# Self-attention of a Perceiver layer: early copy of the turned norm, P turned without duplicates, sums in 64-row matmuls, and a subtraction on VectorE for the output's low part

## What was changed

- VectorE copies the turned norm right behind the scores' subtraction, ahead of the rotation's addition.
- P holds only its high and low part, for two batch rows in each turned block: 8 transposes instead of 16 and one copy of ScalarE instead of two. V is laid in DRAM by part (two stores instead of one) and read back so that 64 rows (twice the 32 rows of V) stand for each batch row; the sums are 32 matmuls of 64 rows instead of 16 of 128.
- ScalarE writes the output's high part by batch pair, and VectorE subtracts it from PSUM for the low part. The negative identity and its matmuls are gone.
- ScalarE takes the weight pieces ahead of the copy of K. TensorE turns P ahead of the scores, does M0 and M1 in a row, and waits for all of the output before Wo.
- A constant of the weight stream gets another name.

```diff
         bank_t, bank_m = ps("a_turn", [P, 1024], F16), ps("a_proj", [P, 512])
-        bank_s, bank_o = ps("a_score", [P, UK, BT, S]), ps("a_sum", [P, BT, AG * S])
+        bank_s, bank_o = ps("a_score", [P, UK, 2, 2, S]), ps("a_sum", [P, UP * AG, 2 * S])
...
-        v_hl, v4 = two("a_vhl", [P, 2, UV], F16), two("a_v4", [P, BT, UV], F16)
+        v_hl, v4 = two("a_vhl", [P, 2, UV], F16), two("a_v4", [P, 2, 2, UV], F16)
...
-        p4, pT = two("a_p4", [P, UK * BT, PARTS, S], F16), two("a_pT", [P, UK, BT, AG * S], F16)
+        p4, pT = two("a_p4", [P, UK, 2, 2, 2, S], F16), two("a_pT", [P, UK, 2, AG * S], F16)
...
+        p_of = lambda u, l: p4[u % 2][:, :, :, :, l, :].rearrange("p k c y s -> p (k c y) s")
+        rows_y = lambda y: slice(2 * y * S, 2 * (y + 1) * S)
+        o_of = lambda u, l, y: oT[u % 2][:, l, :, :, 2 * y:2 * y + 2, :].rearrange("p n g c s -> p (n g) (c s)")
+
         def order_t(t, i):
             out = ["K", "Q0", "Q1"] if has(t) else [None] * 3
-            out += ["P0", "P1"] if has(t - 1) else [None] * 2
-            return out + (["X"] if later(t + 2) else [None])
+            out += ["P"] if has(t - 1) else [None]
+            return out + (["X"] if later(t + 2) else [None]) + [None]
...
-                    sp.dma_start(w["v_rows"][u % 2].rearrange("l b s n -> (b s) l n"), v_hl[u % 2][:]).then_inc(v_saved, 16)
-                    sp.wait_ge(v_saved, 16 * (u + 1))
-                    wait(sp, o_fill, UP * (u - 1))
-                    for r, part in enumerate((0, 0, 1, 1)):
-                        sp.dma_start(v4[u % 2][r * S:(r + 1) * S], w["v_rows"][u % 2, part].rearrange("b s n -> s b n")).then_inc(v_here, 16)
+                    for l in range(2):
+                        sp.dma_start(w["v_rows"][u % 2, :, :, l].rearrange("y c s n -> (y c) s n"), v_hl[u % 2][:, l]).then_inc(v_saved, 16)
+                    sp.wait_ge(v_saved, 2 * 16 * (u + 1))
+                    wait(sp, o_fill, u - 1)
+                    for r in range(PARTS):
+                        sp.dma_start(v4[u % 2][r * S:(r + 1) * S],
+                                     w["v_rows"][u % 2, r // 2].rearrange("c l s n -> s (c l) n")).then_inc(v_here, 16)
...
-                    pool.wait_ge(p_hi, 2 * u + 1)
-                    pool.tensor_tensor(p4[u % 2][:, :, 1, :], s_f[u % 2][:], p4[u % 2][:, :, 0, :], ALU.subtract).then_inc(p_lo, 1)
+                    pool.wait_ge(p_hi, u + 1)
+                    pool.tensor_tensor(p_of(u, 1), s_f[u % 2][:], p_of(u, 0), ALU.subtract).then_inc(p_lo, 1)
...
-                if has(t - 2):
-                    u = t - 2
-                    for n in range(UP):
-                        act.wait_ge(o_rest, UP * u + n + 1)
-                        act.activation(oT[u % 2][:, 1, n], bank_o[n][:].rearrange("p b (g s) -> p g b s", g=AG), ACT.Copy).then_inc(o_read, 1)
-
...
-                    for part in (0, 2):
-                        act.activation(p4[u % 2][:, :, part, :], s_f[u % 2][:], ACT.Copy).then_inc(p_hi, 1)
+                    act.activation(p_of(u, 0), s_f[u % 2][:], ACT.Copy).then_inc(p_hi, 1)
 
                 if has(t + 1):
                     read_q(t, 1)
+
+                for n in pieces.get(t, ()):
+
+                    stream.high(act, n)
+
                 if has(t):
                     u = t
                     wait(act, s_fill, u - 1)
                     read_turned(t, "K", kT[u % 2][:].rearrange("p n k m -> p (n k m)"))
 
-                if has(t - 1):
-                    u = t - 1
-                    act.wait_ge(p_lo, u + 1)
-                    act.activation(p4[u % 2][:, :, 3, :], p4[u % 2][:, :, 1, :], ACT.Copy).then_inc(p_lo2, 1)
-
-                for n in pieces.get(t, ()):
-
-                    stream.high(act, n)
-
...
-                    for n in range(2):
-                        read_turned(t, f"P{n}", pT[u % 2][:, 2 * n:2 * n + 2].rearrange("p k b n -> p (k b n)"))
+                    read_turned(t, "P", pT[u % 2][:].rearrange("p k c n -> p (k c n)"))
...
-                    for n in range(UP):
-                        act.wait_ge(o_fill, UP * u + n + 1)
-                        if has(u - 2):
-                            act.wait_ge(m_fill, projs.filled(u, 0, "W"))
-                        act.activation(oT[u % 2][:, 0, n], bank_o[n][:].rearrange("p b (g s) -> p g b s", g=AG), ACT.Copy).then_inc(o_hi, 1)
+                    act.wait_ge(o_fill, u + 1)
+                    if has(u - 2):
+                        act.wait_ge(m_fill, projs.filled(u, 0, "W"))
+                    for y in range(2):
+                        act.activation(o_of(u, 0, y), bank_o[y][:], ACT.Copy).then_inc(o_hi, 1)
...
                     dve.scalar_tensor_tensor(out=s_f[u % 2][:], in0=bank_s[u % 2][:].rearrange("p k c y s -> p (k c y) s"), scalar=AD ** -0.5,
                                              in1=s_max[:].unsqueeze(2).broadcast_to([P, UK * BT, S]),
                                              op0=ALU.mult, op1=ALU.subtract).then_inc(s_sub, 1)
+
+                if later(t + 2):
+                    dve.wait_ge(t_fill, turns.filled(t, 0, "X"))
+                    dve.tensor_copy(nT[:].rearrange("p l d n -> p (l d n)"), bank_t[turns.bank(t, 0, "X")][:, 0:2 * DK * P]).then_inc(t_read, 1)
...
                     dve.tensor_scalar(p_scl[:], p_inv[:], APS, None, ALU.mult).then_inc(p_invd, 1)
 
+                if has(t - 1):
+                    u = t - 1
+                    for y in range(2):
+                        dve.wait_ge(o_hi, 2 * u + y + 1)
+                        dve.tensor_tensor(o_of(u, 1, y), bank_o[y][:], o_of(u, 0, y), ALU.subtract).then_inc(o_read, 1)
+
                 if later(t + LN):
...
-                if later(t + 2):
-                    dve.wait_ge(t_fill, turns.filled(t, 0, "X"))
-                    dve.tensor_copy(nT[:].rearrange("p l d n -> p (l d n)"), bank_t[turns.bank(t, 0, "X")][:, 0:2 * DK * P]).then_inc(t_read, 1)
...
+            def sum_v(t):
 
                 u = t - 1
+                pe.wait_ge(t_read_act, turns.emptied(t, 0, "P"))
+                wait(pe, o_read, 2 * u)
+                for n in range(UP):
+                    for c in range(2):
+                        for e in range(2):
+                            k = 2 * n + e
+                            for l in range(2):
+                                for y in range(2):
+                                    out = bank_o[y][e * AD:(e + 1) * AD, n * AG:(n + 1) * AG, c * S:(c + 1) * S]
+                                    ins = pe.matmul(out, v4[u % 2][rows_y(y), c, l, k * AD:(k + 1) * AD], pT[u % 2][rows_y(y), k, c, :],
+                                                    start=(n == 0 and c == 0 and l == 0), stop=(l == 1), skip_group_check=True)
                 ins.then_inc(o_fill, 1)
 
-            def take_high(t, n):
-
-                u = t - 2
-                pe.wait_ge(o_hi, UP * u + n + 1)
-                if u == 0:
-                    pe.wait_ge(minus_set, 1)
-                pe.matmul(bank_o[n][:].rearrange("p b (g s) -> p g b s", g=AG), w["minus"][:], oT[u % 2][:, 0, n].rearrange("p g b s -> p g b s"),
-                          start=False, stop=True, skip_group_check=True).then_inc(o_rest, 1)
...
+            def turn_p(t):
+
+                turn(t, "P", [p4[(t - 1) % 2][:, k, c].rearrange("p y l s -> p (y l s)") for k in range(UK) for c in range(2)])
...
-                pe.wait_ge(o_read, UP * u + n + 1)
+                pe.wait_ge(o_read, 2 * (u + 1))
...
-                    project_qkv(t, 0)
-
-                if has(t - 2):
-                    take_high(t, 0)
-                    take_high(t, 1)
-
-                if has(t + 1):
-                    project_qkv(t, 1)
+                    for c in range(2):
+                        project_qkv(t, c)
...
                 if has(t):
                     turn_q(t, 1)
+
+                if has(t - 1):
+                    pe.wait_ge(p_lo, t)
+                    turn_p(t)
+
+                if has(t):
                     pe.wait_ge(t_read_act, turns.emptied(t, 0, "K"))
                     pe.wait_ge(t_read, turns.emptied(t, 0, "Q0"))
                     score(t, 0)
-
-                if has(t - 1):
-                    pe.wait_ge(p_lo2, t)
-                    turn_p(t, 0)
-
-                if has(t):
                     pe.wait_ge(t_read_act, turns.emptied(t, 0, "Q1"))
                     score(t, 1)
-
-                if has(t - 1):
-                    turn_p(t, 1)
```

More of the change, by code:

```diff
@@ L36 @@
 ENDS = XKV * XR + 2
-STREAM_ROWS = 10
-AFTER_CROSS = 6 + STREAM_ROWS
+stream_ROWS = 10
+AFTER_CROSS = 6 + stream_ROWS
 class BankCount:
@@ L302, in tile @@
                     if has(j):
-                        if j < STREAM_ROWS:
+                        if j < stream_ROWS:
                             stream.load(sp, 6 + j)
@@ L502, in tile @@
                         ins.then_inc(exp_done, 1)
-                    if has(j) and j < STREAM_ROWS:
+                    if has(j) and j < stream_ROWS:
```

(55 more changed lines are left out.)

## The computation

```python
q = apply_rope(x @ Wq.T + bq)          # x = layernorm(x), 32 heads
k = apply_rope(x @ Wk.T + bk)          # 8 heads
v = x @ Wv.T + bv
scores = einsum('bkgsd,bktd->bkgst', qg, k) * SCALE
scores = where(causal, scores, -inf)
a = softmax(scores, axis=-1)
o = einsum('bkgst,bktd->bkgsd', a, v)
return o @ Wo.T + bo
```

## Baseline

| | before |
|---|---|
| median of 3 runs | 553.97 us (553.13 to 554.14) |
| profiled execution | 553.21 us, span 551.5 us |
| PE busy | 428.9 us (78%) |
| DVE busy | 363.4 us (66%) |
| ACT busy | 306.0 us (55%) |
| POOL busy | 274.1 us (50%) |
| spans of the cores | 546.2 to 551.5 us |

### Its profile

One profiled execution on the slowest core, in us unless ns is written; L12 is line 12 of the kernel. 1 busy time (PEld: TensorE's weight loads), 2 busy tenths in 40 slices (PEclk: granted clock), 3 DMA queues, 4 the chain that ended last, 5 costly groups with the idle time before them and its releaser, 6 DMA issues. The chain is left out here.

```text
span 551.5 us, 8713 instructions; the slowest of 8 cores (546.2 to 551.5 us)
## 1 busy us (share of the span) xinstructions
PE 428.9 (78%) x3114; PEld 250.9 (45%) x3114; DVE 363.4 (66%) x680; ACT 306.0 (55%) x778; POOL 274.1 (50%) x252
## 2 busy tenths in 40 slices
PE   1574796879988799887996674697987977498994
PEld 0122353544655446544574542255554545254542
DVE  5567769878868886777746467787576763265222
ACT  3442567745757547665735305387685877325440
POOL 1283527945459456492613117667575572205430
PEclk9877899979999999998999689698897989779997
DMA  8723101111101001000000023122122110000001
GB/s 201 227 68 118 60 2 58 60 59 59 59 2 58 22 1 42 6 17 1 9 1 0 1 69 119 31 75 77 42 73 77 52 40 1 10 1 1 0 2 38
DMA packets 18552, 25.35 MB, mean 46 GB/s; under 512 B 2502, under 2 KB 13352, under 8 KB 18364
## 3 DMA queue, kind: packets, MB, share of 16 engines
q1 hardware_dynamic: 18508, 24.78, 15.2%
HBM read 22.97 MB, written 1.80 MB: 45 GB/s over the span
## 5 line engine op out<-in xcount | busy, mean ns | idle before, releaser
L781 PE MATMUL proj<-wkv_hl,c_hl 128*128 128x512 f16 x384 | 100.6, 402 | 25.6 <-DVE v_hl L556 17.1
L781 PEld LDWEIGHTS proj<-wkv_hl,c_hl 128*128 128x128 f16 x384 | 36.6, 101 | 66.5 <-issue 29.2
L378 POOL TENSOR_SCALAR k_ms<-k_ss 128x8 f32<-128x8 f32 x16 | 3.1, 196 | 93.7 <-ACT k_sq L430 93.4
L430 ACT ACTIVATE k_sq<-k_b 128x128 f16<-128x128 f32 x128 | 37.8, 303 | 10.5 <-DVE k_b L567 10.5
L1328 PE MATMUL a_proj<-a_wqkv,nT 128*128 128x512 f16 x144 | 41.5, 431 | 0.0
L441 ACT ACTIVATE late<-turn 128x512 f16<-128x512 f32 x32 | 17.7, 595 | 41.6 <-PE turn L773 41.2
L824 PE MATMUL score<-kT,qT 128*128 128x257 f16 x192 | 28.3, 285 | 13.7 <-DVE kT L562 9.1
L398 POOL TENSOR_TENSOR p_f<-p_f,p_scl 128x1028 f32<-128x1028 f32 x16 | 30.4, 1899 | 16.1 <-DVE p_scl L675 16.1
L1588 POOL TENSOR_TENSOR m_h<-m_hf,m_h 128x512 f16<-128x512 f32 (+1 forms) x18 | 21.2, 1192 | 34.2 <-ACT m_h L1617 34.1
L667 DVE TENSOR_TENSOR k_n<-k_b,k_r 128x1024 f32<-128x1024 f32 x16 | 32.0, 1998 | 8.8 <-POOL k_r L380 8.8
L661 DVE CUSTOM_DVE_ANT_0 s_n<-score,mask_all 128x257 f32<-128x257 f32 x64 | 24.9, 424 | 16.0 <-PE score L824 15.9
(11 more groups left out here) (251 smaller groups left out, 1136.6 us busy)
## 6 DMA issues: line engine op xcount, KB each, us to landing
c_in<-in_ctx SPq DMA_DIRECT2D x16, 256.0 KB, 2.7
w_stage<-in_a_Wqkv SPq DMA_DIRECT2D x6, 512.0 KB, 3.8
w_stage<-in_Wo SPq DMA_DIRECT2D x4, 512.0 KB, 4.1
w_stage<-in_a_Wo SPq DMA_DIRECT2D x4, 512.0 KB, 4.3
a_v<-v_rows SPq DMA_DIRECT2D x32, 64.0 KB, 2.0
w_stage<-in_Wq SPq DMA_DIRECT2D x3, 512.0 KB, 7.4
biases<-in_bq SPq DMA_DIRECT2D x1, 1024.0 KB, 13.3
v_rows<-a_vhl SPq DMA_DIRECT2D x8, 128.0 KB, 1.8
```

Of the source, the lines that this page charges most:

```text
L430: act.activation(k_sq[:, c, k * XD:(k + 1) * XD], k_b[:, c, k * XD:(k + 1) * XD], ACT.Square, accum_out=k_ss[:, c * XKV + k:c * XKV + k + ...
L781: ins = pe.matmul(out[0:a.shape[-1], 0:b.shape[-1]], a, b, start=(n == 0), stop=(n == len(terms) - 1))
```

## On the chip

The edit cost 2.4% of the run time.

| | after |
|---|---|
| median of 9 runs | 567.12 us (565.33 to 573.25) |
| kernel before, 10 runs beside them | 554.17 us |
| ratio after to before | 1.0244, 95% interval 1.0209 to 1.0279 |
| profiled execution | 570.63 us, span 568.9 us (core 7) |
| spans of the cores | 558.2 to 568.9 us |

The account below looks back on a forecast made before the run. TensorE was taken to set the pace, worst at tile ends. Idle 6.6, clock 7, other waits 2 and drain 1 make 16.6 us off; with 3.5 given back, about 13 us less: 541 us, range 534 to 548.

Parts of the forecast that it names:

- The early copy of the turned norm ends 2.2 us of idle time: At three tile ends, TensorE's projection waits less for VectorE's copy of the norm: idle 3 x 2.2 = 6.6 us.
- the clock's 7 us: From the first bias matmul to M1's end at three tile ends, less low clock: 2.5 to 3 x 2.5 = 7 us.
- TensorE's own work hardly moves: On TensorE, transposes (0.45 us) and negative-identity matmuls (0.53 us) go; 16 more sum matmuls cost at most 0.85 us.
- the rival that the 64-row matmuls take twice as long: In TensorE's sums, matmuls twice as long; with ScalarE's load waits, ends at 556 us; slower overall had chance 0.05.
- ScalarE loses five copies a unit: TensorE's waits for ScalarE's a_qT (0.2 to 1.3 us) shrink by 0.3 us for seven units, counted as 2 us.
- VectorE gains two subtractions of 0.69 us: On VectorE, two added subtractions, each as wide as that of the scores, 0.69 us.
- all that is given back is 3.5 us: VectorE's longer list delays weight pieces and first q copy, and GpSimd's q low part has 0.6 us slack: 3.5 us.
- the strongest way to the other side: 64-row matmuls twice as long and ScalarE waiting 2 us a unit for weight loads ahead of K: 556 us; slower 0.05.

## Review

### Why the forecast of 541 us was wrong, and what made the kernel slower

The main cause: in the in-order lists of ScalarE and VectorE, the change put work ahead of copies that TensorE was waiting for. Two such places are worth 10.7 us. With ScalarE's weight pieces (loads for the next stage) put back behind its copy of the turned K out of PSUM, and VectorE's norm put ahead of the two new subtractions for the output's low part, the changed kernel took 556.4 us instead of 567.1; with the pieces alone put back 561.5, with the norm alone 566.5, with the subtractions alone taken off VectorE 558.8. The early copy of the turned norm alone, in the kernel before, took 548.6 us, so the rest of the change costs 18.5 us: 10.7 by these two places, 2.0 more by the subtractions (a difference near the noise), and 5.8 whose cause stays open.

- "The early copy of the turned norm ends 2.2 us of idle time and up to 2.5 us of low clock at three tile ends, 13.6 us in all." Right in mechanism, too large in size. The early copy alone in the old kernel brought TensorE's wait for it from 9.4 to 1.8 us, and the kernel to 548.6 from 553.5: 4.9 us, an interval of 0.5 to 1.3%. The idle time was sized well; the clock's 7 us were not: TensorE's busy time in the stage, for the same work, fell by 3.0 us (116.95 to 113.94). In the changed kernel the wait shrank as well, 9.4 to 3.6 us.
- "TensorE's own work hardly moves; the 64-row matmuls cost at most 0.85 us more." This step held, and the rival that the 64-row matmuls take twice as long did not come true. At full clock the 32 matmuls of 64 rows took 0.65 us in all, against two groups of 0.42 us for the 16 of 128 rows. Worked out from these groups and the length of one matmul (0.22 us in both), they follow each other after 14 ns instead of 29: twice as many in the same time, since those on the two halves of the rows overlap. The Trainium skill, page "TensorEngine Tiling (Array Packing)", section Overview, gives four independent tiles for 64x64 and up to twice the speed where a dimension is at most 64; by that the trace agrees, at 2.1 times. With VectorE freed of the subtractions and both places mended, TensorE's busy time in the stage was 110.4 us, 3.5 less than with the early copy alone (113.9), and the time did not follow.
- "ScalarE loses five copies a unit, so TensorE waits less for it: 2 us." This step failed. ScalarE's busy time in the stage did fall, 100.9 to 77.8 us. But ScalarE works through its list in order, and the weight piece had moved ahead of K's copy: in one unit K was turned at 432.8 us, the piece waited 4.14 us for its load, the copy of K ended at 438.1, and TensorE had stood for 3.21 us. Such waits came to 13.0 us, from 0.7 before; with the pieces put back they were 0.7 us again and the kernel 5.6 us faster. The forecast had named this wait, together with slower 64-row matmuls, as the strongest way to the other side, at 2 us a unit and 556 us, and had given a slower kernel one chance in twenty.
- "VectorE gains two subtractions of 0.69 us; all that is given back is 3.5 us." This failed too. Their own length was sized rightly (0.678 to 0.692 us each), what they pushed was not: without them the changed kernel took 558.8 us instead of 567.1. The norm behind them came to start 0.03 us after a GpSimd operation and took 2.25 us instead of 0.41; ScalarE's copy of it and ScalarE's read of M0 (the first part of the projection, in the bank that Wo needs) then waited in a row, and TensorE stood 5.9 us. With the norm ahead of them the waits at this place fell from 8.6 to 4.5 us. They also feed the wait for K's copy: without them it was 6.3 us instead of 13.0. In the unit looked at, the load of the piece was issued only when VectorE had ended its own half of an earlier piece.
- The forecast had no term at all for Wo's wait for the output's two parts. It was 2.0 us before (and 2.2 us more ahead of the identity matmuls, which are gone) and 10.8 us after, and it stayed at 8.7 us or more in every variant of the changed kernel, with the low part made by VectorE or, as a second copy, by ScalarE. Whether it is what is still missing was not tested.
- Idle time had its price twice, once as a wait and once as a low clock behind it. Within the changed kernel 24 matmuls of Wo took 5.30 us at a granted clock of 0.50 (1.2 GHz) behind the 5.9 us wait, and 2.78 us at 1.00 (2.4 GHz) in a unit where they hardly waited. Over the stage the 192 matmuls of Wo took 33.5 us instead of 25.3. The Trainium skill, page "TensorE: Matmul & The Clock Gate", Part 1, says that the array is granted half its rate when it has been idle; by that the trace agrees, at 0.50.
- Why mending one place alone brings so little: the waits are in a row. With the norm moved but the pieces left, the wait for K's copy rose from 13.0 to 19.3 us. With both places mended and K's low part also moved ahead of the subtractions, Wo's wait for the output rose from 10.3 to 14.5 us (555.0 us); with M0 read earlier instead, to 13.8 us (555.1 us).

What stays open. Counted back, 567.1 us become 556.4 with the two places mended and 554.4 with the output's subtractions taken off VectorE too (ScalarE then copies the high part a second time, so that the output lacks its low part). That is still 5.8 us above the early copy alone, 548.6. What is seen of it: TensorE comes to Wo earlier and stands there, 8.6 us for the bank and 8.7 us for the output, and the 192 matmuls then take 33.8 us against 24.1. In one unit it waited 4.0 us until ScalarE had read M0, which stood behind ScalarE's exponential, copies and high parts. So the way from the scores over VectorE and ScalarE to that read, and not TensorE's work, set when Wo could start there. Which piece of the change does that, the sums and P ahead of the scores, the full wait for both parts of the output ahead of Wo, or the missing identity matmuls that had lain in between, was not taken apart. Moving ScalarE's second copies to the next step did not give it back (556.1 us), so their place alone is not the cause.

### What to carry to other kernels

Before an operation is added or moved in an in-order engine list, read what stands behind it and who waits for that, and ask of whatever stands ahead of a critical copy whether it can itself wait for a load: a piece that waits for its load from HBM ahead of a copy cost 5.6 us here, though ScalarE had 23 us less to do. Price a VectorE operation by where it makes its successors start relative to GpSimd's operations, not by its own length. Count a saving on TensorE only where the wait behind it does not take it up, and then count the clock with it.

### What the runs showed of the hardware that was not expected

Several VectorE operations that read and write SBUF only were held until a GpSimd operation that had started ahead of them ended. The rows of the kernel after, by tile (min/median/max ns, first and last start), and one small operation in its timeline with GpSimd's beside it:

```profile
L1295 DVE TENSOR_SCALAR a_n<-x_all,a_ag,a_r x3: 409/2246/2248, 339.0 to 411.0; 128x256 f32<-128x256 f32 x3
L1300 DVE TENSOR_TENSOR a_khl<-a_qkc,a_khl x8: 679/1670/2653, 339.8 to 464.2; 128x512 f16<-128x512 f32 x8
L1289 DVE TENSOR_TENSOR a_oT<-a_sum,a_oT x16: 678/682/692, 373.0 to 486.9; 128x512 f16<-128x512 f32 x16
```

```profile
367.53 2.35 POOL L1088 TENSOR_TENSOR a_qkc<-a_qf,a_rot_q 128x1024 f32<-128x1024 f32 x1
367.90 2.01 DVE L1256 TENSOR_SCALAR a_smax<-a_stop 128x16 f32<-128x16 f32 x1
```

Even an operation on 16 elements per partition took 2.01 us instead of 0.17 when it fell into the 2.35 us of GpSimd's. It is not so for every operation in SBUF: the statistics of the norm (a_st, one input of 128x256 from SBUF) took 0.41 us beside GpSimd operations that began before and ended after them. And the subtraction that takes its first operand from PSUM was never held: 0.678 to 0.692 us in all 16. The Trainium skill, page "GPSIMD Engine Reference", section Specifications, says that GpSimd shares its SBUF interfaces with VectorE, with contention for VectorE's 2-port mode and for two SBUF inputs. By that the trace agrees for K's low part (two SBUF inputs, 0.68 to 2.65 us) and for the one fed from PSUM. The norm and the 16-element operation have one such input each; whether they ran in the 2-port mode no run here shows.

And 32 matmuls of 64 rows by 64 columns took 0.65 us from the start of the first to the end of the last. The lengths of single matmuls (min/median/max ns), before and after:

```profile
367.58 0.65 PE L1348 MATMUL a_sum<-a_pT,a_v 64*64 64x128 f16 x32 [0.44 <-ACT a_pT L1111]
L1346 PE MATMUL a_sum<-a_pT,a_v x128: 216/219/243, 365.6 to 470.2; 128*64 128x128 f16 x128
L1348 PE MATMUL a_sum<-a_pT,a_v x256: 212/216/313, 367.6 to 485.4; 64*64 64x128 f16 x128
```

Without the last one's own 0.216 us, 31 steps make 0.43 us, an estimate of 14 ns from start to start. Before, 8 matmuls of 128 rows by 64 columns took 0.42 us; without the last one's 0.219 us, 7 steps make 0.20 us, 29 ns. So the same sums took TensorE about as long in either form, 0.45 us of starts. What the new form saves at full clock is mainly the length of one matmul at the end of a group, paid once and not twice.
